# Two transformer layers on one core: score stages joined across the border of two groups, the output projection in the bank of the maxima, head scaling on GpSimd, and another order of stages

## The edit

- The bank uses become functions of the group as well. The first scores of self attention (except in the first pass) start at step 0 in the first pair of banks instead of both halves at step 1 in the two pairs, and the last turned scores of cross attention (except in the last pass) run at steps 25 and 26, one half each, instead of both at step 25.
- The output projection writes into the bank `p_max` instead of `p_unit`.
- The scaling of the heads by the reciprocal sums runs on GpSimd instead of VectorE, at step 7 instead of 8; the reciprocal is a stage of its own.
- `bn_stats` and `bn_aggr` are stages of their own, with other VectorE work between them.
- The loops inside a step stand in another order on TensorE, ScalarE, VectorE and GpSimd, and some units, modulation copies and the numbers of hidden products at each step change.

```diff
-AT_TURN_MAX, AT_EXP, AT_MIX, AT_BLOCKS, AT_HEADS, AT_PROJ, AT_STATS, AT_Z, AT_LNT = 2, 3, 6, 7, 8, 9, 10, 11, 11
-
-ACT_UNIT, ACT_MOD = 0, 0
-DVE_KEYS, DVE_SWAP, DVE_OUT = 1, 1, 0
+AT_TURN_MAX, AT_EXP, AT_MIX, AT_BLOCKS, AT_RDEN, AT_SCALE, AT_HEADS, AT_PROJ, AT_STATS, AT_MOMENTS, AT_Z, AT_LNT = (2, 3, 6, 7, 7, 7, 8, 9, 10, 10, 11, 11)
+
+ACT_UNIT, ACT_MOD = (0, 0)
+DVE_KEYS, DVE_SWAP, DVE_OUT = (1, 1, 0)
 POOL_ROTATE = 1
 KEYS_LAG = 3
-FIRST_STATS, FIRST_Z, FIRST_LNT = -12, -11, -10
-EARLY_STATS = -16
+FIRST_STATS, FIRST_MOMENTS, FIRST_Z, FIRST_LNT = (-11, -11, -10, -9)
+EARLY_STATS, EARLY_MOMENTS = (-16, -16)
 AT_CTX = -3
-AT_MASK = 7
-MOD_AT = (-13, -6, 19)
+AT_MASK = 8
+MOD_AT = (-13, -6, 18)
...
-UNIT_STEPS = ((-6, -5, -3, 2, 3, 4, 6, 7, 11, 14, 16, 18),
-              (-6, -5, -3, 2, 3, 4, 6, 7, 12, 14, 16, 17))
+UNIT_STEPS = ((-6, -5, -3, 2, 3, 4, 6, 9, 11, 14, 16, 18), (-6, -5, -2, 1, 2, 4, 6, 7, 12, 14, 16, 17))
...
-MLP_FROM = PERIOD + 10
-MLP_COUNTS = ((2, 1, 2, 8, 2, 7, 7, 1, 0, 2), (2, 5, 2, 5, 7, 2, 5, 2, 1, 1))
+MLP_FROM = 36
+MLP_COUNTS = ((3, 7, 3, 2, 6, 3, 4, 2, 0, 2), (3, 7, 3, 2, 6, 3, 4, 2, 1, 1))
...
+def opens(group, s):
+    return s == CROSS or group == 0
+
+
+def closes(group, s):
+    return s == SELF or group == GROUPS - 1
+
+
+def score_at(group, step):
     for s, start in enumerate(START):
         for b, h in itertools.product(range(GB), range(2)):
-            if step == start + max(2 * b + h, 1):
+            if step == start + max(2 * b + h, int(opens(group, s))):
                 yield s, b, h
 
 
-def turned_score_at(step):
+def turned_score_at(group, step):
     for s, start in enumerate(START):
         for b, h in itertools.product(range(GB), range(2)):
-            if step == start + AT_EXP + min(2 * b + h, 2 * GB - 2):
+            if step == start + AT_EXP + min(2 * b + h, 2 * GB - 1 - int(closes(group, s))):
                 yield s, b, h
...
-PE_ORDER = ("round", "proj", "max", "norm", "mlp", "first", "unit", "mix")
+PE_ORDER = ('round', 'proj', 'norm', 'max', 'mlp', 'first', 'unit', 'mix')
 PLACE = {stage: n for n, stage in enumerate(PE_ORDER)}
 
 
 BATCHES = [(s, b, START[s] + 2 * b) for s in range(2) for b in range(GB)]
-MIX_BANK = sorted([(at + AT_MIX, PLACE["mix"], "mix", 4 * s + b) for s, b, at in BATCHES]
-                  + [(at + AT_LNT, PLACE["norm"], "norm", 4 * (s + 1) + b) for s, b, at in BATCHES]
-                  + [(FIRST_LNT + b, PLACE["first"], "norm", b) for b in range(GB)])
-UNIT_BANK = [sorted([(at + AT_PROJ, PLACE["proj"], "proj", 4 * s + b) for s, b, at in BATCHES]
-                    + [(step, PLACE["unit"], "unit", n) for n, step in enumerate(steps)]) for steps in UNIT_STEPS]
+HOME = {'mix': 'mix', 'norm': 'mix', 'max': 'max', 'proj': 'max', 'unit': 'unit'}
+USES = [[(at + AT_MIX, PLACE["mix"], "mix", 4 * s + b) for s, b, at in BATCHES]
+        + [(at + AT_TURN_MAX, PLACE["max"], "max", 4 * s + b) for s, b, at in BATCHES]
+        + [(at + AT_LNT, PLACE["norm"], "norm", 4 * (s + 1) + b) for s, b, at in BATCHES]
+        + [(FIRST_LNT + b, PLACE["first"], "norm", b) for b in range(GB)]
+        + [(at + AT_PROJ, PLACE["proj"], "proj", 4 * s + b) for s, b, at in BATCHES]
+        + [(step, PLACE["unit"], "unit", n) for n, step in enumerate(steps)] for steps in UNIT_STEPS]
+BANK_USES = {home: [sorted(use for use in uses if HOME[use[2]] == home) for uses in USES] for home in ("mix", "max", "unit")}
...
+        home = {"mix": p_mix, "max": p_max, "unit": p_unit}
+        p_norm, p_proj = home[HOME["norm"]], home[HOME["proj"]]
         mix_by_slot = p_mix[:].rearrange("p (c q e i) -> p c e q i", c=CT, q=N // 32, e=2)
         up_ring = [score_t[:, 0], score_t[:, 1], score[:, 0], score[:, 1]]
 
-        def score_banks(b, h):
-            return score_t if b == 0 and h == 1 else score
-
-        def turned_banks(b, h):
-            return score if b == GB - 1 and h == 1 else score_t
+        def score_banks(group, s, b, h):
+            return score_t if opens(group, s) and b == 0 and h == 1 else score
+
+        def turned_banks(group, s, b, h):
+            return score if closes(group, s) and b == GB - 1 and h == 1 else score_t
...
-            def bank_free(group, banks, stage, n):
-
-                before = use_before(banks, stage, n)
+            def bank_free(group, stage, n):
+
+                before = use_before(around(group, *BANK_USES[HOME[stage]]), stage, n)
...
+                elif stage == "max":
+                    pe.wait_ge(queries_less[1], (group + d) * 8 + m + 1)
                 elif stage == "proj":
                     pe.wait_ge(y_moved, (group + d) * 8 + m + 1)
...
-                elif b == 0:
+                elif b == 0 and opens(group, s):
                     pe.wait_ge(exps_made, group * 16 + 2 * j)
                 else:
-                    pe.wait_ge(max_made, group * 16 + 2 * j + h - (1 if b == 1 and h == 0 else 0))
+                    pe.wait_ge(max_made, group * 16 + 2 * j + h - int(opens(group, s) and b == 1 and h == 0))
...
-                if 0 < b + h and (b < GB - 1 or h == 0):
+                if not (opens(group, s) and b + h == 0) and not (closes(group, s) and b == GB - 1 and h == 1):
                     pe.wait_ge(exps_made, group * 16 + 2 * j + h)
...
             def turn_max(group, j):
                 pe.wait_ge(max_made, group * 16 + 2 * j + 2)
-                if group or j:
-                    pe.wait_ge(queries_less[1], group * 8 + j)
+                bank_free(group, "max", j)
                 pe.transpose(p_max[:, 0:P], neg_max[:, j % 2, :], ident[:]).then_inc(max_turned, 1)
...
-                bank_free(group, around(group, *UNIT_BANK), "proj", j)
+                bank_free(group, "proj", j)
                 for t in range(CT):
-                    mm = pe.matmul(p_unit[:, 0:D], heads_t[:, t, :], w_out[:, s, t, :], start=(t == 0), stop=(t == CT - 1))
+                    mm = pe.matmul(p_proj[:, 0:D], heads_t[:, t, :], w_out[:, s, t, :], start=(t == 0), stop=(t == CT - 1))
                 mm.then_inc(projected, 1)
...
                     for group, step in live(t):
+                        for s, b in batch_at(step, AT_LNT):
+                            turn_z(group, s + 1, b)
+                    for group, step in live(t):
                         for s, b in batch_at(step, AT_TURN_MAX):
                             turn_max(group, 4 * s + b)
-                    for group, step in live(t):
-                        for s, b in batch_at(step, AT_LNT):
-                            turn_z(group, s + 1, b)
                     for group, step in live(t):
...
                 for t in STEPS:
-                    if t in FIRST_HI_AT:
-                        split_weights(FIRST_HI_AT[t])
                     for group, step in live(t):
                         if step == AT_CTX:
                             split_ctx(group)
                         if (group, step) in SPLIT_AT:
                             new_weights((group, step))
+                    if t in FIRST_HI_AT:
+                        split_weights(FIRST_HI_AT[t])
+                    for group, step in live(t):
+                        for s, b, h in turned_score_at(group, step):
+                            exps(group, s, b, h)
+                    for group, step in live(t):
+                        if layer_of(group) == 1 and step in KEYS_AT:
+                            low_keys(group, KEYS_AT[step])
                     for group, step in live(t):
                         for n in GELU_AT[layer_of(group)].get(step, ()):
                             gelu(group, n)
                     for group, step in live(t):
-                        if layer_of(group) == 1 and step in KEYS_AT:
-                            low_keys(group, KEYS_AT[step])
-                    for group, step in live(t):
-                        for s, b, h in turned_score_at(step):
-                            exps(group, s, b, h)
+                        for k, b in normed_at(step, AT_LNT + ACT_MOD, FIRST_LNT + ACT_MOD):
+                            modulate(group, k, b)
                     for group, step in live(t):
                         if step == PRIME_GELU:
                             act.activation(primed[:], cond[:, 0, 0:1], ACT.Gelu)
                         elif step == PRIME_EXP[layer_of(group)]:
                             act.activation(primed[:], cond[:, 0, 0:1], ACT.Exp)
-                    for group, step in live(t):
-                        for k, b in normed_at(step, AT_LNT + ACT_MOD, FIRST_LNT + ACT_MOD):
-                            modulate(group, k, b)
...
-            def moments(group, k, b):
+            def row_stats(group, k, b):
                 if k == 0:
                     dve.wait_ge(x_loaded[b], group * 16 + 16)
                 else:
                     attended(dve, group, 4 * (k - 1) + b)
                 src = (x_new[:], x, x2)[k]
                 dve.bn_stats(stats[:, k, b, :], src[:, b, :]).then_inc(stats_made[k], 1)
```

(121 more changed lines are left out.)

12 lines of the change are left out of this document (5 added, 7 removed).

## The computation

```python
# layer 0 (16 heads of 16 features; _ln: mean and variance over the features)
mod = silu(t_emb) @ ada_w + ada_b                       # shifts, scales, gates
q, k, v = split((_ln(x) * (1 + scale_sa) + shift_sa) @ qkv_w + qkv_b)
x = x + gate_sa * (softmax(q @ k.T * SCALE) @ v @ sa_proj_w + sa_proj_b)
q = _ln(x) @ q_w + q_b;  k, v = split(context @ kv_w + kv_b)
x = x + softmax(where(mask, -inf, q @ k.T * SCALE)) @ v @ ca_proj_w + ca_proj_b
h = gelu((_ln(x) * (1 + scale_ff) + shift_ff) @ fc1_w + fc1_b)
x = x + gate_ff * (h @ fc2_w + fc2_b)
# layer 1
q, k, v = split(_adaln(x, emb, ln1_w, ln1_b) @ qkv_w.T);  q, k = _rope(q), _rope(k)
x = x + _attn(q, k, v) @ sa_out_w.T
q = _rope(_adaln(x, emb, ln2_w, ln2_b) @ q_w.T); k = _rope(context @ k_w.T); v = context @ v_w.T
x = x + _attn(q, k, v) @ ca_out_w.T
x = x + gelu(_adaln(x, emb, ln3_w, ln3_b) @ ffn_w1.T + ffn_b1) @ ffn_w2.T + ffn_b2
```

## Baseline

| what | before |
|---|---|
| time, median of 3 (lowest to highest) | 1623.37 us (1621.5 to 1623.74) |
| the profiled execution: its time, and the span of its trace | 1625.34 us, 1623.5 us |
| TensorE busy, matmuls | 1421.7 us (88%), x16864 |
| VectorE busy | 1176.4 us (72%), x2407 |
| ScalarE busy | 928.6 us (57%), x1754 |
| GpSimd busy | 734.4 us (45%), x982 |
| granted TensorE clock, mean over the span | 0.961 |

### Profiler output for the unedited kernel

How to read it: one execution, slowest core, us unless ns; L and a number is a source line. 1 busy time by engine, 2 the same in 40 slices (tenths; PEclk the granted TensorE clock), 3 DMA queues, 4 the chain that set the end, 5 groups by cost and what they waited for, 6 DMA issues and landing times. The chain is left out here.

```text
span 1623.5 us, 42844 instructions
## 1 busy us (share of the span) xinstructions
PE 1421.7 (88%) x16864; PEld 1221.0 (75%) x16864; DVE 1176.4 (72%) x2407; ACT 928.6 (57%) x1754; POOL 734.4 (45%) x982
## 2 busy tenths in 40 slices
PE   5888999889899988989798888989889898898977
PEld 4767878778787877878687786868778687786866
DVE  5667676767767676776887878777787778777763
ACT  3355656557565655756466564655646466564644
POOL 3133424334342433435657465563745647456421
PEclk9989999999999999999998999999999999999997
DMA  6110101101010010101111000000000000000000
GB/s 219 49 46 10 43 19 29 41 13 57 10 40 22 29 41 13 57 9 44 35 47 60 15 20 16 15 27 8 21 15 15 28 12 18 18 11 15 2 14 14
DMA packets 34245, 49.27 MB, mean 30 GB/s; under 512 B 3489, under 2 KB 24929, under 8 KB 34049
## 3 DMA queue, kind: packets, MB, share of 16 engines
q1 hardware_dynamic: 33760, 46.01, 9.0%
q10 hardware_dynamic: 288, 0.52, 0.1%
HBM read 38.08 MB, written 8.45 MB: 29 GB/s over the span
## 5 line engine op out<-in xcount | busy, mean ns | idle before, releaser
L1065 DVE TENSOR_REDUCE neg_max<-score 128x8 f32<-128x1024 f32 x224 | 272.8, 1218 | 86.2 <-PE score L645 77.0
L645 PE MATMUL score<-k_t,q_t 32*128 32x256 f32 x1792 | 253.8, 400 | 46.2 <-DVE neg_max L1065 18.0
L666 PE MATMUL score_t<-q_less,k_t 32*128 32x128 f32 x3584 | 267.7, 289 | 26.7 <-DVE q_less L1075 25.4
L943 ACT ACTIVATE probs_t<-score_t 128x1024 f32<-128x1024 f32 x168 | 172.1, 1024 | 164.1 <-PE score_t L666 116.1
L666 PEld LDWEIGHTS score_t<-q_less,k_t 32*128 32x128 f32 x3584 | 224.5, 191 | 37.9 <-DVE q_less L1075 29.0
L645 PEld LDWEIGHTS score<-k_t,q_t 32*128 32x128 f32 x1792 | 164.2, 187 | 87.1 <-DVE neg_max L1065 45.4
L858 ACT ACTIVATE xt<-p_mix,mod_now 128x128 f32<-128x128 f32 x384 | 154.4, 455 | 123.8 <-PE p_mix L570 104.8
L1122 DVE TENSOR_TENSOR hid_lo<-hid,hid_hi 128x256 fp32r<-128x256 f32 x256 | 129.9, 518 | 103.7 <-ACT hid L928 101.6
L1282 POOL TENSOR_TENSOR xt_lo<-xt,xt_hi 128x256 fp32r<-128x256 f32 x128 | 96.1, 751 | 199.8 <-ACT xt_hi L863 199.0
L713 PE MATMUL p_unit<-w_out,heads_t 128*128 128x256 f32 x512 | 153.8, 426 | 19.6 <-ACT q_t L902 8.2
L543 PE MATMUL p_out<-w_hi,hid_lo 128*128 128x256 f32 x512 | 149.5, 292 | 0.9 <-DVE hid_lo L1122 0.3
(11 more groups left out here) (154 smaller groups left out, 4076.5 us busy)
## 6 DMA issues: line engine op xcount, KB each, us to landing
ctxt<-in_ctxT SPq DMA_DIRECT2D x16, 512.0 KB, 3.7
side<-gates SPq DMA_DIRECT2D x15, 512.0 KB, 4.5
x_new<-in_x SPq DMA_DIRECT2D x32, 128.0 KB, 2.0
x_mid<-xs SPq DMA_DIRECT2D x8, 512.0 KB, 3.4
x_new<-x_mid SPq DMA_DIRECT2D x32, 128.0 KB, 2.0
out<-xs SPq DMA_DIRECT2D x8, 512.0 KB, 3.0
k_t<-in_L_f_wT SPq DMA_DIRECT2D x2, 1024.0 KB, 5.4
probs_t<-in_L_xcond_fc_w SPq DMA_DIRECT2D x1, 1024.0 KB, 8.5
```

The costliest lines, as they stand in the source:

```text
L645: mm = pe.matmul(score_banks(b, h)[:, r % 2, t * 2 * N:(t + 1) * 2 * N].rearrange("p (e n) -> p e n", e=2), q_t[s][rows(r), t, tokens], k_ ...
L666: mm = pe.matmul(turned_banks(b, h)[:, r % 2, x * N:(x + 1) * N], k_t[s][rows(r), t, e, tokens], q_less[rows(r), j % 2, t, e, :], start=Tr ...
L943: op = act.activation(dst, src, ACT.Exp)
L1065: dve.tensor_reduce(by_half[:, 2 * h:2 * h + 2, 0:CT, :], score_banks(b, h)[:].rearrange("p r (t e n) -> p r t e n", t=CT, e=2), AX.X, ALU ...
```

## Expected

TensorE was taken to bound the kernel, with only its idle time removable. Half of four waits, about 41 us over 1500 us, less a quarter for new waits, left about 31 us: 1592 us, 1560 to 1620 in 8 of 10 cases.

## Timing with the edit

The edit saved 4.4% of the run time.

The changed kernel takes 1550.84 us (median of 4, 1545.95 to 1557.24) against 1623.55 us before: a ratio of 0.9557, 95% interval 0.9521 to 0.9593, so 4.4% faster. Its profiled execution has a span of 1544.2 us against 1623.5 us.

A forecast was written before the change was run, and what follows sets the result against it.

The forecast's parts named there:

- The side: Sign of the whole-kernel change: faster 0.86, within 0.2% 0.05, slower 0.09.
- four waits: TensorE's short waits inside a step, 61 us from 400 to 1500 us; half was to go, about 41 us over 1500 us.
- the lowered queries: TensorE's wait inside a step for the lowered queries, 24.6 us from 400 to 1500 us, to be shortened.
- the moved mixture: TensorE's wait for the moved mixture in the bank the normalised rows share, 14.9 us from 400 to 1500 us.
- the maxima: TensorE's wait inside a step for the maxima, 13.4 us from 400 to 1500 us, to be shortened.
- one of the rows of the unit bank: TensorE's wait for the output sum that still holds the projection unit's bank, 8.1 us from 400 to 1500 us.
- new waits: A quarter off the gain, for the bank shared by projection and maxima and for GpSimd scaling between two VectorE stages.
- only idle time can go: On TensorE, work unchanged; idle about 10 us per 100 in the first layer, 12 in the second, some 160 us.
- The way to the other side: Second layer: scaling queues behind GpSimd's rotations, head transpose blocks row maxima; about 1635 us; slower had 0.09.
- the scaling was charged 0.3 us each: Head scaling on GpSimd: 758 to 817 ns instead of 475 on VectorE, 0.3 us more in each of 128 batches.
- The shared bank of maxima and projection: A transposed maximum waits for the previous step's output sum; charged with the GpSimd scaling, a quarter of the gain.

## Looking back

### Why the prediction was wrong

The forecast was 1592 us, 1560 to 1620; measured 1550.8 us, 4.4% faster than before. The side was right; the forecast gain of 31 us is less than half of the 73 us measured. Between the two traces TensorE's idle time fell by 54.2 us and its busy time by 25.1 us.

**The main cause of the gain.** The output projection left the bank of the query, key and value units, and the units and hidden products moved to steps that fit; joined attentions, the new orders and head scaling on GpSimd are then worth 68 us on top. With the projection back in the unit bank alone the kernel took 1606.6 us, 56 us more, and TensorE's waits before that bank stood at 64.7 us instead of 25.0. With both step tables back alone it took 1628.2 us, the whole gain lost. Yet bank and tables alone brought 4 us (1618.4), and everything else without them cost 17 us (1640.7).

**The step that failed first: the sum was made of four waits.** They were the lowered queries, the moved mixture, the maxima and one of the rows of the unit bank, 61 us from 400 to 1500 us, of which half was to go; less a quarter for new waits, that gave 31 us of idle time. The four did fall, to 35.9 us in that window: 0.5, 7.3, 28.1 and none. But the unit bank was priced at the 8.1 us of one row. Its other rows for the projection and the output sums (5.4 us for moved units, 4.1 for queries, 2.6 for the biased sums, 1.1 for keys in the same stretch) had no term, and all went. Over the whole span the kernel before has

```profile
PE score_t L666 <- DVE q_less L1075: 25.4, 15, 3.0
PE p_mix L570 <- DVE mix_blocks L1085: 23.0, 29, 1.6
PE score L645 <- DVE neg_max L1065: 18.0, 23, 1.3
...
PE p_unit L713 <- ACT q_t L902: 8.2, 8, 1.0
PE p_unit L543 <- DVE xs L1110: 8.1, 7, 1.5
...
PE p_unit L713 <- ACT side L898: 6.2, 8, 0.8
...
PE p_unit L543 <- DVE delta L1114: 4.5, 9, 0.9
PE p_unit L713 <- DVE k_t L1036: 4.2, 8, 2.1
```

and the changed one

```profile
PE score L659 <- DVE neg_max L1080: 31.4, 42, 2.4
...
PE p_mix L584 <- DVE mix_blocks L1099: 10.7, 11, 1.7
...
PE score_t L680 <- DVE q_less L1090: 1.2, 7, 0.2
```

So the four fell from 74.5 to 43.3 us, by 31.2, and the unit bank's rows without a term (8.2, 6.2, 4.5 and 4.2) by 23.1. Together that is the 54.2 us; all other waits, the new ones too, come out even. The four gave 31 us where 41 were expected over the span, and the 10 us charged for new waits did not show in the balance. These two errors cancel, and the miss in the idle time is the 23 us of the unit bank.

**The busy time was taken for fixed.** The prediction held that only idle time can go, since the change removes no matmul, and gave busy time no term. It fell by 25.1 us. The clock can account for a fall of this size. Inside the stretches at the half clock TensorE was busy for 109.8 us before and 50.5 us after, and there the products of a unit started every 213 ns against 117 ns at the full clock (medians, kernel before). At 45% of the 59.3 us, what the clock gave back is 27 us by this estimate. With the projection back in the unit bank TensorE was busy for 115.7 us in such stretches, an estimate of 29 us more than in the changed kernel, and its whole busy time was 32.6 us longer: about half of what that bank costs is paid, by this estimate, at the low clock and not as waits. The account does not close everywhere. With the joining alone taken back it was 99.4 us, an estimate of 22 us more, yet the busy time was only 4.2 us longer; what offset it stays open. And a fill does not buy this gain cheaply: five unused products in the idle spell of each pass, without the joining, took 22 us off the low time but 4 us off the kernel, since they held TensorE for 20.9 us themselves.

**The step tables had no term at all.** They were read as a detail. With the old numbers of hidden products a step a first-layer pass took 92.7 us instead of 88.5; with the old steps of the units a second-layer pass 99.5 instead of 94.1. Putting two units of the second layer one step later did most of the latter, 38 us: GpSimd has to rotate the queries, three products of 1.3 us behind the head scaling, and ended them 2 us after TensorE had run out of work.

**The parts were added, and they do not add.** Taken away one at a time from the changed kernel they cost 22 (joining), 22 (orders), 17 (scaling), 56 (bank), 45 and 17 us (units, hidden products). Added to the kernel before, joining gave 4 us and the bank alone, with a few small shifts of steps, lost 9. The rotation suggests one way how: TensorE's unexplained waits before the scores, which in the stretch read with the units a step late were the rotation, were 3.5 us in the kernel before, 13.0 us with joining, orders and scaling but the old steps and bank, 24.4 us with the new bank and the units a step late, and 2.1 us in the changed kernel. That scores due earlier and a busier GpSimd pay only once the units come earlier fits these numbers, and is argued from them, not isolated. For the other pairs no such chain was followed.

**The way to the other side, and its answer.** It said that GpSimd's scaling and rotations would collide in the second layer, about 1635 us. The collision is real: the late rotation above is one. That the kernel with joining, orders and scaling but the old steps and bank took 1640.7 us is no proof of the number, since three parts differ at once. And the scaling was charged 0.3 us each over VectorE's 475 ns; it took a mean of 628 ns on GpSimd, half of that charge.

**The shared bank of maxima and projection** was charged, with the scaling, a quarter of the gain. It cost less: in the changed kernel no row of TensorE waits before a transposed maximum, and before the projection 1.4 us are left, for the transposed heads and not for the bank.

### What to carry to other kernels

In a kernel of short stages in lockstep, price a bank by all rows that wait for any of its uses, not by the largest, and give the busy time a term where the waits that go are followed by a low clock: here it fell by 25.1 us with the same matmuls. When a change moves steps as well as work, the table of steps is a term of its own: ask for each producer that moved which engine's chain it feeds and by how much that chain ends before its consumer. And parts of such a change should be taken out of the finished version as well as added to the old one, since here the first gave 17 to 56 us for each single part and the second 4 us at best.

### What the hardware showed unasked

The subtraction that splits the hidden values (128x256, two SBUF inputs on VectorE) has a median of 426 ns in both kernels, but single ones took up to 1515 ns after and 1403 before, and the mean rose from 518 to 610 ns. From 348.86 us four of them took 3.53 us, twice the 1.70 us of four medians, while GpSimd ran multiplications and additions with two inputs:

```profile
348.86 3.53 DVE L1132 TENSOR_TENSOR hid_lo<-hid,hid_hi 128x256 fp32r<-128x256 f32 x4 [0.36 <-ACT hid L941]
...
348.73 0.74 POOL L1332 TENSOR_TENSOR delta_m<-delta_m,side 128x256 f32<-128x256 f32 x1
349.54 0.80 POOL L1335 TENSOR_TENSOR xs<-xs,delta_m 128x256 f32<-128x256 f32 x1
350.31 0.92 POOL L1332 TENSOR_TENSOR delta_m<-delta_m,side 128x256 f32<-128x256 f32 x1
351.30 0.80 POOL L1335 TENSOR_TENSOR xs<-xs,delta_m 128x256 f32<-128x256 f32 x1
```

With the old numbers of hidden products a step the mean was 524 ns, with the scaling back on VectorE 605 ns: the mean follows the table of hidden products more than the scaling. That it depends on which of GpSimd's operations fall beside the subtraction is argued from the stretch above. The Trainium skill, "GPSIMD Engine Reference", Key points, says that GpSimd shares its SBUF interfaces with VectorE and contends with instructions of two SBUF inputs; the overlap above agrees with it. Its Engine selection calls GpSimd about twice as slow for elementwise work of two inputs; here the head scaling took a mean of 628 ns on GpSimd against 554 ns on VectorE before, 1.13 times, and by medians 622 against 417 ns, 1.49 times (single ones on VectorE took up to 2573 ns). Both are less than that page's factor.
